# Softmax sums of an attention kernel: some probability tiles merged by accumulating DMAs, the ones-matmuls gathered at the end of a unit, and a seventh score bank

### What does this kernel compute?

```python
q = (x @ Wq).reshape(b, t, KV, G, D)
k = (x @ Wk).reshape(b, t, KV, D)
v = (x @ Wv).reshape(b, t, KV, D)
scores = jnp.einsum('bqhgd,bkhd->bhgqk', q, k) * scale
scores = jnp.where(causal_mask, scores, -jnp.inf)
w = jax.nn.softmax(scores, axis=-1)
y = jnp.einsum('bhgqk,bkhd->bqhgd', w, v)
return y.reshape(b, t, H * D) @ Wo
```

### Which lines change?

- The ones-matmuls on single tiles are gone. In units of block j = 1, 2 and 3 the tiles `CHAIN[j]` are left out of VectorE's sum; the later ones are added into the first, tile 0, by accumulating DMAs from SBUF to SBUF that GpSimd issues, one after the other. At the end of the unit TensorE runs ones-matmuls on tile 0 and on acc, one burst.
- All other tiles, the short diagonal ones too, are added by VectorE, in the order of `add_order`.
- The steps of a unit are tile 0, the four diagonal tiles, then the rest.
- Two PSUM banks were shared by y and the sums in turns. Now y has one bank, ScalarE copies it to SBUF at the end of the unit, and the other bank joins the ring, which has seven; the sums take the ring's next bank.
- There are seven probability slots, given out by a plan, and three buffers for q in place of four.
- A batch never holds rounds of two units; the last round of each unit is a batch of its own.

```diff
 bank = [banks[:, i, :] for i in range(8)]
-ring = [bank[i] for i in (4, 5, 0, 1, 2, 3)]
+ring = [bank[i] for i in (4, 5, 0, 1, 2, 3, 7)]
 NRING = len(ring)
-y_bank, sum_bank = [bank[6], bank[7]], [bank[7], bank[6]]
+y_bank = bank[6]
 g_all = sb("g_all", [P, NT, E], F32)
...
 sbk = ExitStack()
-NP_SLOT = 6
+NP_SLOT, NQ = 7, 3
 k_stack = [sb(f"k_stack{s}", [KROWS, T], F32R, sbk) for s in range(2)]
-q_stack = [sb(f"q_stack{j}", [KROWS, G, TB], F32R, sbk) for j in range(NB)]
+q_stack = [sb(f"q_stack{n}", [KROWS, G, TB], F32R, sbk) for n in range(NQ)]
...
-    full, d = list(range(TT * j)), TT * j
-    if not j:
-        return list(range(TT))
-    return [0, d, 1, d + 1, 2, d + 2, d + 3] + full[3:]
+    d = TT * j
+    return [0, d, d + 1, d + 2, d + 3] + list(range(1, d)) if j else list(range(TT))
...
+CHAIN = {1: (0, 5), 2: (0, 9, 3), 3: (0, 13, 3, 6)}
 steps = [(h, j, i) for h in range(KV) for j in range(NB) for i in order(j)]
 NS = len(steps)
...
     return k + 1 == NS or unit(k + 1) != unit(k)
-def sum_on_pe(k):
-    _, j, i = steps[k]
-    return diag(k) >= (1 if j else TT - 1) or (j == NB - 1 and i in EXTRA)
-def first_on_pe(k):
-    return sum_on_pe(k) and not any(sum_on_pe(n) for n in range(k) if unit(n) == unit(k))
 rounds = []
 for k in range(NS):
...
 N_ROUNDS = len(rounds)
+batches = [[0]]
+for m in range(1, N_ROUNDS):
+    n = len(batches[-1])
+    if n == BATCH or last_of_unit(rounds[m - 1][-1]):
+        batches.append([m])
+    else:
+        batches[-1].append(m)
 round_of = {k: m for m, ks in enumerate(rounds) for k in ks}
 def held(k):
-    return prob[round_of[k] % NP_SLOT], (0 if diag(k) == TT - 1 else first_q(k))
+    return prob[slot_of[round_of[k]]], (0 if diag(k) == TT - 1 else first_q(k))
...
     _, k, g0, g1 = events[e]
-    to = ring[e % NRING]
+    to = ring[in_ring["event", e]]
     if g1 - g0 > 1:
         return to.rearrange("p (g t) -> p g t", g=g1 - g0)
     return to.rearrange("p (g t) -> p g t", g=1)[:, :, first_q(k):TB]
-masks, adds, mm, aa = [], [], 0, 0
+masks, mm = [], 0
 for k in range(NS):
     mm += diag(k) >= 0
...
-    adds.append(aa + (steps[k][2] == 0))
-def summed_before(k):
-    return [n for n in range(k) if unit(n) == unit(k) and not sum_on_pe(n)]
+def step_of(u, i):
+    return steps.index((u // NB, u % NB, i))
+chains = {u: [step_of(u, i) for i in CHAIN[u % NB]] for u in range(KV * NB) if u % NB in CHAIN}
+receivers = [ks[0] for ks in chains.values()]
+merge_no = {}
+for u in chains:
+    for k in sorted(chains[u][1:]):
+        merge_no[k] = len(merge_no) + 1
+merges_to = {u: max(merge_no[k] for k in chains[u][1:]) for u in chains}
+add_order, adds, aa = [], {}, 0
+for u in range(KV * NB):
+    own = [k for k in range(NS) if unit(k) == u and k not in chains.get(u, ())]
+    if u % NB:
+        own.sort(key=lambda k: (diag(k) != 0, steps[k][2] != 1, k))
+    add_order.append(own)
+    for n, k in enumerate(own):
+        aa += n > 0 or u % NB == 0
+        adds[k] = aa + (n == 0)
+N_ADDS = aa
+free_at, slot_of, held_before = [0] * NP_SLOT, [], []
+for m, ks in enumerate(rounds):
+    s = min(range(NP_SLOT), key=lambda n: free_at[n])
+    held_before.append(max([n for n in range(m) if slot_of[n] == s], default=None))
+    slot_of.append(s)
+    ends = max(n for n in range(N_ROUNDS) if unit(rounds[n][0]) == unit(ks[0]))
+    free_at[s] = max([m + 4] + [ends + 3 for k in ks if k in receivers] + [m + 7 for k in ks if k in merge_no])
+in_ring, before_in_ring, order_in_ring = {}, {}, []
+for b in range(len(batches) + 1):
+    if b < len(batches):
+        order_in_ring += [("event", e) for e in range(first_event[batches[b][0]],
+                                                      first_event[batches[b][-1] + 1])]
+    for n in batches[b - 1] if b else []:
+        if last_of_unit(rounds[n][-1]):
+            order_in_ring.append(("unit", unit(rounds[n][-1])))
+for n, use in enumerate(order_in_ring):
+    in_ring[use] = n % NRING
+    before_in_ring[use] = order_in_ring[n - NRING] if n >= NRING else None
+def sum_bank(u):
+    return ring[in_ring["unit", u]]
+out_bank = [b for n, b in enumerate(ring) if n != in_ring["unit", KV * NB - 1]][:4]
 range_steps = [(j, i) for j in range(NB) for i in range(TT * (j + 1))]
...
+    def merge(k):
+        u, no = unit(k), merge_no[k]
+        to, q0 = chains[u][0], first_q(k)
+        pool.wait_ge(S["exp_done"], events_to(k))
+        pool.wait_ge(S["pv_done"], round_of[to] + 1)
+        if diag(k) >= 0:
+            pool.wait_ge(S["mask_done"], masks[k])
+        if no > 1:
+            pool.wait_ge(S["merged"], 16 * (no - 1))
+        pool.dma_start(held(to)[0][:, :, q0:TB], held(k)[0][:, :, q0:TB], accum_op=ALU.add
+                       ).then_inc(S["merged"], 16)
     for k in range(NS):
         if diag(k) >= 0:
...
+            for n in range(k - TT + 1, k):
+                if n in merge_no:
+                    merge(n)
+        elif diag(k) < 0 and k in merge_no:
+            merge(k)
...
-    for e, (m, k, g0, g1) in enumerate(events):
-        if m >= NP_SLOT and e == first_event[m]:
-            act.wait_ge(S["pv_done"], m - NP_SLOT + 1)
-            freed = [n for n in rounds[m - NP_SLOT] if not sum_on_pe(n)]
-            if freed:
-                act.wait_ge(S["added"], adds[freed[-1]])
+    def evict(e):
+        m, k, g0, g1 = events[e]
+        if held_before[m] is not None and e == first_event[m]:
+            act.wait_ge(S["pv_done"], held_before[m] + 1)
+            for n in rounds[held_before[m]]:
+                if n in receivers:
+                    act.wait_ge(S["sum_done"], unit(n) + 1)
+                elif n in merge_no:
+                    act.wait_ge(S["merged"], 16 * merge_no[n])
+                else:
+                    act.wait_ge(S["added"], adds[n])
         p, c0 = held(k)
         act.wait_ge(S["scored"], e + 1)
         a(p[:, g0:g1, c0:c0 + TB - first_q(k)], score_out(e), ACT.Exp, scale=SCALE
           ).then_inc(S["exp_done"], 1)
+    def copy_y(u):
+        h, j = u // NB, u % NB
+        act.wait_ge(S["pv_done"], 1 + max(n for n in range(N_ROUNDS) if unit(rounds[n][0]) == u))
+        a(yT[:, h, j * TB:(j + 1) * TB], y_bank, ACT.Copy).then_inc(S["y_copied"], 1)
+    for b in range(len(batches) + 1):
+        if b < len(batches):
+            for e in range(first_event[batches[b][0]], first_event[batches[b][-1] + 1]):
+                evict(e)
+        for n in batches[b - 1] if b else []:
+            if last_of_unit(rounds[n][-1]):
+                copy_y(unit(rounds[n][-1]))
...
+    def ring_free(kind, n):
+        before = before_in_ring[kind, n]
+        if before:
+            if before[0] == "event":
+                pe.wait_ge(S["exp_done"], before[1] + 1)
+            else:
+                pe.wait_ge(S["sums_taken"], before[1] + 1)
     def scores(e):
         m, k, g0, g1 = events[e]
...
             pe.wait_ge(q_loaded[j], h * 64 + 64)
             if j == 0:
                 pe.wait_ge(k_loaded[h % 2], h // 2 * 48 + 48)
-        if 2 <= e < NRING:
+        if 2 <= e < 2 + TT:
             pe.wait_ge(S["f_taken"], (NB - 1) * TT + e - 1)
-        if e >= NRING:
-            pe.wait_ge(S["exp_done"], e - NRING + 1)
-        last = mm_(score_out(e), k_stack[h % 2][:, i * P:(i + 1) * P], q_stack[j][:, g0:g1, first_q(k):TB],
+        ring_free("event", e)
+        last = mm_(score_out(e), k_stack[h % 2][:, i * P:(i + 1) * P], q_stack[unit(k) % NQ][:, g0:g1, first_q(k):TB],
...
         if i == 0:
             if u:
-                pe.wait_ge(S["sums_taken"], u)
-            if u == 0:
+                pe.wait_ge(S["y_copied"], u)
+            else:
                 pe.wait_ge(S["v_copied"], NT)
-        if sum_on_pe(k):
-            if first_on_pe(k) and u:
-                pe.wait_ge(S["y_made"], u)
-            for g in range(G):
-                mm_(sum_bank[u % 2][g * D:(g + 1) * D, q0:TB], ones32[:, :], p[:, g, c0:c0 + TB - q0],
-                    start=first_on_pe(k), stop=False, skip_group_check=True)
         for g in range(G):
-            last = mm_(y_bank[u % 2][g * D:(g + 1) * D, q0:TB], v_all[:, i, h * D:(h + 1) * D],
+            last = mm_(y_bank[g * D:(g + 1) * D, q0:TB], v_all[:, i, h * D:(h + 1) * D],
                        p[:, g, c0:c0 + TB - q0], start=(i == 0), stop=last_of_unit(k))
         if k == rounds[round_of[k]][-1]:
...
         u = unit(k)
-        pe.wait_ge(S["added"], adds[k])
+        ring_free("unit", u)
+        if u in chains:
+            pe.wait_ge(S["merged"], 16 * merges_to[u])
+            for g in range(G):
+                mm_(sum_bank(u)[g * D:(g + 1) * D, :], ones32[:, :], held(chains[u][0])[0][:, g, :],
+                    start=True, stop=False, skip_group_check=True)
+        pe.wait_ge(S["added"], adds[add_order[u][-1]])
         for g in range(G):
-            last = mm_(sum_bank[u % 2][g * D:(g + 1) * D, :], ones32[:, :], acc[u % 2][:, g, :],
-                       start=False, stop=True, skip_group_check=True)
```

(86 more changed lines are left out.)

### What did one profiled run look like?

One profiled execution on the slowest core, in us unless ns is written; L12 is line 12 of the kernel. 1 busy time (PEld: TensorE's weight loads), 2 busy tenths in 40 slices (PEclk: granted clock), 3 DMA queues, 4 the chain that ended last, 5 costly groups with the idle time before them and its releaser, 6 DMA issues.

```text
span 532.4 us, 8732 instructions
## 1 busy us (share of the span) xinstructions
PE 512.0 (96%) x3326; PEld 314.6 (59%) x3326; DVE 382.4 (72%) x452; ACT 345.1 (65%) x694; POOL 116.4 (22%) x100
## 2 busy tenths in 40 slices
PE   6999999999998999999999999999999999998997
PEld 6788888888883453544453544453544453536885
DVE  6476274364253888997788997788997788996554
ACT  3432332423307889897888897888997888995330
POOL 1560000020002330302330302330302330317440
PEclk9899999999999999999999999999999999998999
DMA  7890320601797202016302015202010000022552
GB/s 219 317 332 4 131 68 0 196 1 51 201 214 157 63 2 60 1 35 147 62 1 62 1 38 145 62 1 61 1 47 16 1 1 1 1 87 97 179 172 99
DMA packets 23578, 44.38 MB, mean 83 GB/s; under 512 B 2768, under 2 KB 3792, under 8 KB 23120
## 3 DMA queue, kind: packets, MB, share of 16 engines
q1 hardware_dynamic: 23536, 43.82, 29.4%
HBM read 28.87 MB, written 14.94 MB: 82 GB/s over the span
## 4 chain that ended last, share of the span: by engine, by line
PE 87%; DVE 6%; ACT 3%; DMA 1%; issue 1%; SPq 0%; DVEq 0%; ACTq 0%
PE banks L710 26%; PE banks L734 22%; PE banks L617 11%; PE banks L634 10%; PE banks L767 9%; PE banks L731 4%; ACT prob L560 3%; PE banks L744 3%; PE banks L587 2%; DVE acc L1001 2%; DMA g_all<-in_wq 1%; DVE sumT L1009 1%; PE banks L603 1%; DVE stats L810 0%; DVE meanvar L817 0%
## 5 line engine op out<-in xcount | busy, mean ns | idle before, releaser
L560 ACT ACTIVATE prob<-banks 128x512 f32<-128x512 f32 (+1 forms) x560 | 274.7, 618 | 47.8 <-PE banks L710 45.8
L1001 DVE TENSOR_TENSOR acc<-acc,prob 128x2048 f32<-128x2048 f32 (+1 forms) x84 | 198.0, 2357 | 14.1 <-ACT prob L560 5.7
L710 PE MATMUL banks<-q_stack,k_stack 98*128 98x512 f32 (+1 forms) x560 | 154.5, 412 | 0.2
L710 PEld LDWEIGHTS banks<-q_stack,k_stack 98*128 98x128 f32 x560 | 99.1, 187 | 86.7 <-ACT prob L560 58.0
L734 PE MATMUL banks<-prob,v_all 128*32 128x512 f32 (+3 forms) x1280 | 137.1, 533 | 7.4 <-DVE sumT L1009 7.4
L477 POOL TENSOR_SCALAR_AFFINE_SELECT prob<-prob 128x512 f32<-128x512 f32 x64 | 69.7, 1101 | 277.7 <-ACT prob L560 277.7
L734 PEld LDWEIGHTS banks<-prob,v_all 128*32 128x32 f32 x1280 | 35.1, 109 | 64.0 <-issue 32.4
L1001 DVE TENSOR_TENSOR acc<-prob 128x2048 f32<-128x2048 f32 (+1 forms) x16 | 34.4, 2148 | 4.3 <-ACT prob L560 4.3
L1009 DVE STREAM_TRANSPOSE sumT<-banks 128x512 f32<-128x512 f32 x16 | 11.5, 717 | 30.7 <-PE banks L744 30.7
L731 PE MATMUL banks<-prob,ones 128*32 128x128 f32 (+3 forms) x352 | 28.4, 394 | 0.0
L634 PE MATMUL banks<-wT_h,xT_h 128*128 128x512 f32 x64 | 25.8, 404 | 0.0
(11 more groups left out here) (140 smaller groups left out, 590.0 us busy)
## 6 DMA issues: line engine op xcount, KB each, us to landing
q_stack<-q_scr SPq DMA_DIRECT2D x48, 256.0 KB
x_re<-in_x SPq DMA_DIRECT2D x4, 1024.0 KB, 6.0
out<-o_st SPq DMA_DIRECT2D x16, 256.0 KB, 2.0
x_all<-in_x SPq DMA_DIRECT2D x3, 1024.0 KB, 14.9
k_stack<-k_scr SPq DMA_DIRECT2D x12, 256.0 KB, 6.9
x_all<-in_x SPq DMA_DIRECT2D x4, 256.0 KB, 3.5
g_all<-in_wq SPq DMA_DIRECT2D x1, 1024.0 KB, 7.7
g_all<-in_wT SPq DMA_DIRECT2D x1, 1024.0 KB, 13.1
```

Source lines behind the costliest of these rows:

```text
L560: a(p[:, g0:g1, c0:c0 + TB - first_q(k)], score_out(e), ACT.Exp, scale=SCALE).then_inc(S["exp_done"], 1)
L710: last = mm_(score_out(e), k_stack[h % 2][:, i * P:(i + 1) * P], q_stack[j][:, g0:g1, first_q(k):TB], start=True, stop=True)
L1001: v.tensor_tensor(to[:, :, q0:TB], before[:, :, q0:TB], p[:, :, c0:c0 + TB - q0], ALU.add).then_inc(S["added"], 1)
```

### How fast was the old version?

| | |
|---|---|
| median of 3 runs | 536.8 us (536.75 to 536.99) |
| the profiled execution | 534.11 us, span 532.4 us |
| PE / DVE / ACT / POOL busy | 512.0 / 382.4 / 345.1 / 116.4 us |
| granted TensorE clock, mean | 0.994 |

### What happened to the run time?

Slower: a run takes 0.53% more time than it did.

| | before | changed |
|---|---|---|
| median of 20 runs | 536.32 us (533.96 to 539.05) | 538.66 us (534.78 to 541.57) |
| ratio | | 1.0053 (1.0035 to 1.007) |
| the profiled execution, span | 534.11 us, 532.4 us | 539.82 us, 538.1 us |
| PE / DVE / ACT busy | 512.0 / 382.4 / 345.1 us | 505.0 / 356.9 / 350.4 us |
| granted TensorE clock, mean | 0.994 | 0.978 |

The forecast was 522 us; the kernel became half a per cent slower. In the changed kernel L800 is the scores, L818 the values, L830 and L834 the ones-matmuls on the chained tile and on acc, L628 the exponential, L635 the copy of y, L1093 the adds of VectorE, L1100 the transpose of the sums, L524 the accumulating DMAs.

What follows compares the result with a forecast made beforehand. ScalarE bounds full rounds; savings count only where it idled, taken to be at unit ends. Terms -20 -7 +10 +4 +2 make -11 us, with 4 us more gained: 537 - 15 = 522 us, range 511 to 537.

Steps and rivals of the forecast that it cites:

- the 15 us that the forecast had: Whole kernel: the net gain forecast, 11 us from the sum plus some 4 us, taking 537 to 522 us.
- In full rounds ScalarE and TensorE are level, and only the ends of units have something to gain.: Batches of full rounds: eight evictions take ScalarE 4.05 us, TensorE 4.0 us; ScalarE's 45.8 us of waits lie around unit ends.
- The single-tile ones-matmuls give 20 us back, and the 7.4 us in which the values waited for the transpose go.: TensorE: removing L731, 4% of the chain, saves some 20 us; the values' wait for the sums' transpose saves 7.4 us.
- VectorE will end 3 to 5 us behind the last eviction; I give back 2 us for that.: Ends of units with four and eight off-diagonal tiles: bursts wait for VectorE, partly behind the next batch's evictions, costing 2 us.
- VectorE starts later in a unit.: VectorE's adds: some 23 us less in all, but started later in a unit, after the diagonal steps.
- Slow accumulating DMAs are the way to the other side, 552 us.: Unit ends: 20 us per DMA would mean 5 us waits in 12 units, giving 552 us; strongest way to slower, chance 0.18.
- The chance for "slower": Whole kernel: probability 0.18 of a slower result, its strongest way being slow accumulating DMAs; faster had 0.78, same 0.04.
- The seventh bank and the cut batches give some 4 us.: ScalarE's waits: the seventh bank and the batches cut at the unit give some of them back, say 4 us.

### Why was the prediction wrong?

The main cause: in the changed kernel VectorE ends its sum after the last round of a unit, and the ones-matmuls, which stand ahead of the next batch's scores on TensorE, wait for it, 18.4 us in all (3.4 us before). ScalarE gets no scores meanwhile. With these ones-matmuls put one batch later, and the order of the banks and the time for which a slot is held following from that, the time is 522.85 us, ratio 0.978 to the kernel before, in place of 1.0053, and these waits are 2.2 us. With the ones-matmuls at their place and two short adds per unit left out of VectorE's work in twelve of the sixteen units, the ratio is 0.985 and the waits are 9.6 us.

That 522.85 us stands beside the forecast of 522 us says little for the sum: it is another kernel, and the kernel before ran at 534.02 us beside it, where the forecast started from 537. By units at full clock the moved burst leaves a head 2.84 us shorter than before (76.66 against 79.50 us), 11.4 us over the four heads, of the 15 us that the forecast had.

- **"In full rounds ScalarE and TensorE are level, and only the ends of units have something to gain."** It held. In the last unit of the changed kernel ScalarE did 22 exponentials in 11.16 us without a pause, 0.51 us each, as the prediction had it. Its waits for scores were 41.2 us in 42 waits over the attention and fell to 27.0 us when the burst was moved; the time followed.
- **"The single-tile ones-matmuls give 20 us back, and the 7.4 us in which the values waited for the transpose go."** TensorE's busy time fell by 7 us net and the wait for the transpose is gone from the trace. But a wait came in at the same places, the ends of units, so ScalarE's idle time ahead of its exponentials is 46.4 us where it was 45.8.
- **"VectorE will end 3 to 5 us behind the last eviction; I give back 2 us for that."** This is the step that failed: the 2 us. The lag itself was forecast about right, 5.4 us in a unit of eight tiles and 4.7 us in one of twelve, and ScalarE's exponentials (evictions) of the next batch do cover 4.0 us of it. But what is left over is far more than 2 us: the bursts of these units waited 10.2 us. It also comes at the worst place, since the burst stands in TensorE's stream ahead of the scores after that. ScalarE's stock, the batch that is already scored, runs out before those scores come, and it stands still for 2.02 us in a unit of eight, where it was 1.29 us before. And the sum left units out: 6.9 us more of such waits are in three units of four tiles, where VectorE now also adds the last tile, and 1.4 us in three units of sixteen, in all 18.4 us in 14 waits, up to 2.3 us. Leaving out 1.9 us of VectorE's adds in each of twelve units made the kernel 11.6 us faster than the changed one by medians (527.06 against 538.66 us, in different sets of runs).
- **"VectorE starts later in a unit."** It does, because of two parts together: tile 0 goes to the chain, and the diagonal tiles come ahead of tile 1, so that its first add has to wait for the sixth tile of the unit. VectorE idles 48.1 us there. With the DMAs left out in both, the earlier order of tiles gave ratio 0.981 and diagonal tiles first 1.011, with the same adds, and the waits of the burst in the units of eight and twelve tiles were gone. In the units of sixteen the late start is made good before the end: with two short adds per unit left out VectorE stood idle for 1.19 us ahead of its last five adds, and the wait and the unit's length (30.86 us) stayed.
- **"Slow accumulating DMAs are the way to the other side, 552 us."** They were not what ate the gain: with all 24 left out the kernel took 538.7 us (what one of them cost in the last unit is told below). A 1 MB one lands in 7.8 us, not 20. The chance for "slower" rested on the wrong mechanism. They are near to mattering, though: with the earlier order of tiles and the DMAs in, they start two steps later, TensorE waits 75.3 us for them and the kernel takes 618 us. With the diagonal tiles first the chain ends in time (3.0 us of waits in all), but that same order makes VectorE start late.
- **"The seventh bank and the cut batches give some 4 us."** The cut alone, put into the kernel before, gave 0.9984 (0.9963 to 1.0005): about nothing. The seventh bank was not tried alone.
- **The clock was not in the sum.** At full clock a head of four units takes 79.77 us, before 79.50: level. What the trace shows beyond that is the clock behind the new idle times of TensorE: after the wait of 2.29 us at 328 us the granted clock was 0.50 (1.2 GHz) for some 6 us, and the next unit took 3.2 us more. Of the 20 runs of the changed kernel the two with a mean clock of 0.994 took 534.8 and 537.3 us, and the four at 0.977 to 0.978 539.8 to 541.6 us. How much of the 2.3 us between the medians is the clock and how much the last unit stays open; no kernel was run that changes the clock alone. The Trainium skill, "TensorE: Matmul & The Clock Gate", Part 1, has the idle engine's clock at 1.2 GHz and a busy one's at 2.4; the trace shows these two levels, 0.50 and 1.00.
- **The last unit** took 33.41 us where the other units of its kind took 30.9. There the last merge took 9.4 us from issue to landing, the slowest of the 24, and TensorE waited 3.0 us for it; with the DMAs left out this unit took 30.85 us. The clock fell behind that wait too (0.50 from 485 us on), and the two groups of eight ones-matmuls took 1.93 and 1.96 us there, where eight took 1.06 us at full clock. The late merge set off both, and the trace doesn't say what each cost alone.

### What carries over to other kernels?

An engine that works through its stream in order and feeds the bottleneck should not hold a wait for a slower helper ahead of the feed. Put the work that needs the late result behind the next batch's feed, which here was worth 0.978 against 1.0053 with the same work. When work is moved off such an engine, look first at when its other suppliers start and end in that stage, not at their busy share: VectorE was busy 66% of the span, and TensorE waited for it at 14 of the 16 units' ends. Ask this for each kind of unit by itself, as the same wait had three origins here. And an order of steps serves several consumers at once: the one that let the chained DMAs end in time made VectorE's sum start late.

### What did the runs show of the hardware?

An accumulating DMA from SBUF to SBUF of 1 MB lands in 7.8 us by the median and one of 768 KB in 6.9 us, against 6.3 us for a plain load of 1 MB from HBM in the same kernel; GpSimd is held 1.08 us to issue each, and 22 MB of them beside the attention made neither the scores (0.408 us each with them, 0.406 without) nor the exponentials (0.710 and 0.711 us) longer. All 24 went over the software queue:

```profile
q1 hardware_dynamic: 23536, 43.82, 28.6%
q0 software_dynamic: 8064, 22.02, 23.2%
```

The Trainium skill, "DMA: Bandwidth & Descriptors", section "SWDGE vs HWDGE vs iDMA", says that only GpSimd's software path accumulates; the trace agrees as far as it goes, with all 22.02 MB on that queue. The same page, section "Anatomy of one DMA", fits a DMA of this path at 2.0 us plus its bytes over 436 GB/s, by which 1 MB would be an estimated 4.4 us; the 7.8 us measured here for an accumulating one decides.

An idle time of TensorE of 2.29 us at the end of a unit did not always bring the clock down: behind the one that ends at 328.7 us the granted clock was 0.50 for some 6 us, and behind the same one 80 us earlier, at 248.9 us, it stayed at 1.00 and the next unit at its 16.49 us.
